# The second attention's weighted sum of values turned round: V stationary, P streaming, and the softmax sums divided by way of memory

### Which function is being tuned?

```
logits = jnp.einsum('btkgd,bTkd->bkgtT', q, k) * ATTN_MULT
logits = MAX_ATTN_VAL * jnp.tanh(logits / MAX_ATTN_VAL)
weights = jax.nn.softmax(jnp.where(m, logits, -1e30), axis=-1)
attn = jnp.einsum('bkgtT,bTkd->btkgd', weights, v)
return attn.reshape(b, t, h * d) @ Wo
```

### Which lines change?

V's high part, V's low part and then again V's high part are the stationary operands, and all 4 x 128 columns of P stream. The result has value columns on partitions and queries along the free axis, as the output projection takes it, and the four transposes are gone. The sums come from two more matmuls with a stationary operand of eight columns of ones, into one bank with the scores. ScalarE copies the sums to SBUF, a transfer spreads row 0 over 64 partitions, VectorE takes the reciprocal of 64 x 8 values, a transfer stores them in a row of memory, and a third one loads this row to all 128 partitions; VectorE multiplies with it. Division and split into high and low part come one step after the scores, the output projection two steps after. The query projection now stands behind the weighted sum in the step, and the output projection before it. The transfers of weight slices are issued one per step among the new ones, and GpSimd takes one slice per step.

```diff
+        den_row = nc.dram_tensor("den_row", (1, D), F32, kind="Internal").ap()
...
-        V = [sb(f"V1{s}", [P, 2, VE], F32R) for s in "hl"]
+        V = [sb(f"V1{s}", [P, 2, E1], F32R) for s in "hl"]
         E = sb("E", [P, W1])
         Ph, Pl = sb("Ph", [P, W1], F32R), sb("Pl", [P, W1], F32R)
-        rden, A = sb("rden1", [P, J1]), sb("A1", [P, J1, E1])
-        AT = [sb(f"AT{s}", [P, 2, J1, P], F32R) for s in "hl"]
+        A = sb("A1", [P, J1, E1])
+        ones, sums = sb("ones", [P, SUMS], F32R), sb("sums", [SUMS, W1])
+        spread, over_sums = sb("spread", [HALF_P, W1 // HALF_P]), sb("over_sums", [P, W1])
+        AT = [sb(f"AT{s}", [P, J1, P], F32R) for s in "hl"]
...
-        psV = ps[:, 5:7, 0:2 * VE].rearrange("p c (j e) -> p c j e", e=VE)
-        psA = ps[:, 5, :]
+        psD = ps[0:SUMS, 4, :]
+        psO = lambda s: ps[:, 5 + s % 2, :]
...
-        plan = {1: [0], 2: [1], 3: [2], 4: [3], 5: [4, 5], 6: [6, 7]}
+        def plan(g, b):
+            if g == G1 - 1:
+                return [(g, SLICES - 1)] if b == 0 else [(G1, b - 1)] if b <= KC else []
+            if b == 0:
+                return [(g, SLICES - 1)] if g else []
+            return [(g + 1, b - 1)]
...
-            for u in range(2):
-                dve.memset(V[0][:, u, E1:VE].bitcast(F32), 1.0).then_inc(S["preset"], 1)
-                dve.memset(V[1][:, u, E1:VE].bitcast(F32), 0.0).then_inc(S["preset"], 1)
+            dve.memset(ones[:].bitcast(F32), 1.0).then_inc(S["preset"], 1)
...
+                load(sp, 1, range(2))
                 sp.wait_ge(w_ffn1_stored, 16 * KC)
-                load(sp, G1, ffn_slices)
-                for a in range(2):
-                    half = t["L1_ffn_bias"][a * D // 2:(a + 1) * D // 2]
-                    sp.dma_start(add_bias[:, a], half.partition_broadcast(P)).then_inc(S["f_bias_loaded"], 16)
+                def body(g, n, b, s, last):
+                    sp.wait_ge(S["sum_out"], s + 1)
+                    need(sp, S["over_stored"], 16 * s)
+                    sp.dma_start(spread[:], sums[0:1, :].rearrange("o (p c) -> o p c", p=HALF_P))\
+                      .then_inc(S["sum_spread"], 16)
+                    sp.wait_ge(S["over_ready"], s + 1)
+                    need(sp, S["over_loaded"], 16 * s)
+                    sp.dma_start(den_row.rearrange("o (p c) -> (o p) c", p=HALF_P), spread[:])\
+                      .then_inc(S["over_stored"], 16)
+                    sp.wait_ge(S["over_stored"], 16 * (s + 1))
+                    need(sp, S["a_ready"], s)
+                    sp.dma_start(over_sums[:], den_row[0].partition_broadcast(P)).then_inc(S["over_loaded"], 16)
+                    at = s + SLICES + 1
+                    if s and at < G1 * SLICES + len(ffn_slices):
+                        load(sp, at // SLICES, [at % SLICES])
...
+                    for group, w in plan(g, b):
+                        pool.wait_ge(S["k_hi"], s + 2)
+                        split_lo(pool, group, group % 2, w)
...
+                def output(s):
+                    g, b = s // B, s % B
+                    if b == 0:
+                        pe.wait_ge(S["w_lo"], (g + 1) * SLICES)
+                    pe.wait_ge(S["at_lo"], s + 1)
+                    need(pe, S["x_added"], s)
+                    for i in range(J1):
+                        j = order(b // 2 % 2)[i]
+                        last = mm3(pe, psY, AT[0][:, i], AT[1][:, i], Wo[g % 2][0][:, j], Wo[g % 2][1][:, j],
                                    i == 0, i == J1 - 1)
-                    return last
+                    last.then_inc(S["y_psum"], 1)
+                def weigh(s, u):
+                    if first_step(s):
+                        pe.wait_ge(S["preset"], 1)
+                    pe.wait_ge(S["p_lo"], s + 1)
+                    pe.matmul(psD, ones[:], Ph[:], start=True, stop=False)
+                    pe.matmul(psD, ones[:], Pl[:], start=False, stop=True).then_inc(S["sum_psum"], 1)
+                    need(pe, S["a_ready"], s - 1)
+                    mm3(pe, psO(s), V[0][:, u], V[1][:, u], Ph[:], Pl[:], True, True).then_inc(S["pv_psum"], 1)
                 def body(g, n, b, s, last_group):
                     u, pp = b % 2, b // 2 % 2
                     pe.wait_ge(S["q_lo"], s + 2 - u)
                     pe.wait_ge(S["k_lo"], s + 1)
+                    need(pe, S["sum_out"], s)
                     mm3(pe, psS, KTh[:], KTl[:], *[x[:, slots(pp), :, u].rearrange("p a h n -> p (a h) n") for x in QT], True, True)\
                         .then_inc(S["s_psum"], 1)
                     if follows(s, 1):
                         n2, b2 = (n, b + 1) if b + 1 < B else (1 - n, 0)
                         pe.wait_ge(S["v_lo"], s + 1)
                         project_kv(n2, b2)
+                    if s >= 2:
+                        output(s - 2)
+                    if follows(s, 1):
+                        turn_k(s + 1)
+                    if first_step(s):
+                        turn_x(6)
+                        turn_x(7)
+                        pe.wait_ge(S["xt_lo"], B)
+                    weigh(s, u)
...
-                        turn_k(s + 1)
                         project_q(n3, pair, half, 1).then_inc(S["q_psum"], 1)
...
-                    pe.wait_ge(S["at_lo"], s + 1)
-                    for j in range(J1):
-                        p = slice(j * P, (j + 1) * P)
-                        last = mm3(pe, psV[:, j // 2, j % 2], Ph[:, p], Pl[:, p], V[0][:, u], V[1][:, u], True, True)
-                    last.then_inc(S["pv_psum"], 1)
-                    n0, pp0 = n if b else 1 - n, (b - 1) % B // 2 % 2
-                    pe.wait_ge(S["x_added"], s + 1)
-                    if b == 1:
-                        pe.wait_ge(S["w_lo"], (g + 1) * SLICES)
-                    if not first_step(s):
-                        output(n0, 1 - u, pp0, (0, 1))
-                    pe.wait_ge(S["a_ready"], s + 2)
-                    for j in range(J1):
-                        last = pe.transpose(psA[:, j * P:(j + 1) * P], A[:, j], ident[:])
-                    last.then_inc(S["at_psum"], 1)
-                    if first_step(s):
-                        pe.sem_inc(S["y_psum"], 1)
-                    else:
-                        output(n0, 1 - u, pp0, (2, 3)).then_inc(S["y_psum"], 1)
...
+                output(STEPS - 2)
+                ffn_turn(3)
                 ffn_product(2)
-                ffn_turn(3)
-                pe.wait_ge(S["at_lo"], STEPS + 1)
-                pe.wait_ge(S["x_added"], STEPS + 1)
-                output(1, 1, 1, range(J1)).then_inc(S["y_psum"], 1)
-                for r in range(4, B):
+                ffn_turn(4)
+                ffn_product(3)
+                output(STEPS - 1)
+                for r in range(5, B):
...
+                def sums_out(s):
+                    act.wait_ge(S["sum_psum"], s + 1)
+                    need(act, S["sum_spread"], 16 * s)
+                    act.activation(sums[:], psD, ACT.Copy).then_inc(S["sum_out"], 1)
+                def turned_high(s):
+                    act.wait_ge(S["a_ready"], s + 1)
+                    need(act, S["y_psum"], s)
+                    act.activation(AT[0][:], A[:], ACT.Copy).then_inc(S["at_hi"], 1)
...
+                    for group, w in plan(g, b):
+                        split_hi(act, group, group % 2, w)
+                    if follows(s, 1):
                         k_high(s + 1)
                     if first_step(s):
                         x_high(6)
                         x_high(7)
+                    sums_out(s)
                     if follows(s, 2):
                         q_high(s + 2, ahead // 2 % 2, ahead % 2)
-                    for w in (ffn_plan if last_group else plan).get(b, []):
-                        split_hi(act, g + 1, 1 - n, w)
+                    if s:
+                        turned_high(s - 1)
                     if s >= STEPS - 3:
                         ffn_high(s - (STEPS - 3))
-                    act.wait_ge(S["at_psum"], s + 1)
-                    act.activation(AT[0][:, u], psA.rearrange("p (j n) -> p j n", j=J1), ACT.Copy).then_inc(S["at_hi"], 1)
...
-                def add(s, b):
-                    dve.wait_ge(S["y_psum"], s)
-                    dve.tensor_tensor(X[:, b], psY, X[:, b], ALU.add).then_inc(S["x_added"], 1)
-                for name in ("at_lo", "a_ready", "x_added"):
-                    dve.sem_inc(S[name], 1)
+                def add(s):
+                    dve.wait_ge(S["y_psum"], s + 1)
+                    dve.tensor_tensor(X[:, s % B], psY, X[:, s % B], ALU.add).then_inc(S["x_added"], 1)
+                def over(s):
+                    dve.wait_ge(S["sum_spread"], 16 * (s + 1))
+                    dve.reciprocal(spread[:], spread[:]).then_inc(S["over_ready"], 1)
+                def normalize(s):
+                    dve.wait_ge(S["pv_psum"], s + 1)
+                    dve.wait_ge(S["over_loaded"], 16 * (s + 1))
```

(160 more changed lines are left out.)

### Where does the old version spend its time?

One profiled execution on the slowest core, in us unless ns is written; L12 is line 12 of the kernel. 1 busy time (PEld: TensorE's weight loads), 2 busy tenths in 40 slices (PEclk: granted clock), 3 DMA queues, 4 the chain that ended last, 5 costly groups with the idle time before them and its releaser, 6 DMA issues.

```text
span 1308.3 us, 19807 instructions
## 1 busy us (share of the span) xinstructions
PE 1187.3 (91%) x7254; PEld 1035.8 (79%) x7254; DVE 993.3 (76%) x1832; ACT 628.5 (48%) x1130; POOL 321.5 (25%) x284
## 2 busy tenths in 40 slices
PE   6699998677859996989689999999999999999998
PEld 6588886466648885677589999999999999999877
DVE  4667775578677886995578788887878878787885
ACT  4477775256411111543356555555555555555541
POOL 2566664576100000000312121120201212011132
PEclk9799999799879998899799999999999999999989
DMA  5000000443100002000301011010111101101001
GB/s 209 1 1 0 0 0 1 121 133 106 39 17 1 0 0 74 13 1 0 109 15 44 25 40 42 25 54 17 34 36 33 50 25 33 38 29 33 25 9 57
DMA packets 23472, 48.74 MB, mean 37 GB/s; under 512 B 2768, under 2 KB 5712, under 8 KB 23392
## 3 DMA queue, kind: packets, MB, share of 16 engines
q1 hardware_dynamic: 20800, 39.22, 9.5%
q0 software_dynamic: 2592, 8.46, 2.3%
HBM read 41.70 MB, written 5.96 MB: 36 GB/s over the span
## 4 chain that ended last, share of the span: by engine, by line
PE 48%; DVE 3%; ACT 1%; DMA 0%; issue 0%; SPq 0%; DVEq 0%
PE ps L31 15%; PE ps L32 15%; PE ps L33 15%; PE ps L1864 2%; PE ps L1800 1%; DMA raw_in<-in_Wqkv 0%; DVE E L2164 0%; DVE stats L2128 0%; DVE X L2075 0%; DVE T L2033 0%; DVE xh L2090 0%; DVE XTl L2095 0%; PE ps L1875 0%; DVE Pl L2174 0%; PE ps L1894 0%
## 5 line engine op out<-in xcount | busy, mean ns | idle before, releaser
L550 POOL TENSOR_TENSOR PTl<-PT,PTh 128x512 fp32r<-128x512 f32 x64 | 82.5, 1290 | 61.7 <-ACT PTh L478 61.7
L2049 DVE TENSOR_TENSOR QT1l<-T,QT1h 128x512 fp32r<-128x512 f32 x64 | 95.9, 1498 | 1.2 <-ACT QT1h L1950 1.2
L2019 ACT ACTIVATE ATh<-ps 128x512 fp32r<-128x512 f32 x64 | 38.4, 599 | 98.8 <-PE ps L1864 98.8
L1944 ACT ACTIVATE SW<-ps 64x512 f32<-64x512 f32 x128 | 75.9, 593 | 18.7 <-DVE T L2033 16.2
L1996 ACT ACTIVATE E<-ps 128x512 f32<-128x512 f32 x64 | 38.3, 598 | 94.1 <-PE ps L33 94.0
L1687 POOL TENSOR_TENSOR Wi0l<-stage,Wi0h 128x768 fp32r<-128x768 f32 (+1 forms) x18 | 31.2, 1736 | 205.3 <-ACT Wi0h L1682 205.3
L1687 POOL TENSOR_TENSOR Wi1l<-stage,Wi1h 128x768 fp32r<-128x768 f32 x16 | 29.7, 1855 | 200.3 <-ACT Wi1h L1682 200.3
L31 PE MATMUL ps<-XTh,Wi0h 128*128 128x256 f32 x256 | 75.9, 296 | 0.0
L1950 ACT ACTIVATE QT1h<-T 128x512 fp32r<-128x512 f32 x64 | 40.4, 631 | 72.5 <-DVE T L2044 72.5
L31 PE MATMUL ps<-XTh,Wi1h 128*128 128x256 f32 x256 | 75.1, 293 | 0.0
L32 PE MATMUL ps<-XTl,Wi0h 128*128 128x256 f32 x256 | 73.1, 286 | 0.0
(11 more groups left out here) (351 smaller groups left out, 4209.9 us busy)
## 6 DMA issues: line engine op xcount, KB each, us to landing
stage<-in_Wqkv SPq DMA_DIRECT2D x30, 384.0 KB, 3.2
stage<-in_Wo SPq DMA_DIRECT2D x28, 256.0 KB, 3.0
ctx_in<-in_ctx SPq DMA_DIRECT2D x8, 256.0 KB, 6.0
X<-in_x SPq DMA_DIRECT2D x1, 2048.0 KB, 11.4
w_down_quantized<-H SPq DMA_DIRECT2D x8, 256.0 KB, 2.1
wdT<-w_down_quantized SPq DMA_DIRECT2D x2, 1024.0 KB, 6.3
out_x<-X SPq DMA_DIRECT2D x8, 256.0 KB, 2.0
wq_in<-in_L_xattn_Wq SPq DMA_DIRECT2D x1, 1024.0 KB, 13.3
```

Source lines behind the costliest of these rows:

```text
L550: pool.tensor_tensor(by_group(PTs[1], g), by_head(PT[:, g % 2]), by_group(PTs[0], g).bitcast(F32), ALU.subtract).then_inc(pt_lo, 1)
L1944: act.activation(SW[to * HF:(to + 1) * HF], psQ(half)[(1 - to) * HF:(2 - to) * HF], ACT.Copy)\
L2019: act.activation(AT[0][:, u], psA.rearrange("p (j n) -> p j n", j=J1), ACT.Copy).then_inc(S["at_hi"], 1)
L2049: dve.tensor_tensor(QT[1][:, at], T[:], QT[0][:, at].bitcast(F32), ALU.subtract)\
```

### How fast was the old version?

| | |
|---|---|
| median of three runs | 1311.87 us (1310.13 to 1312.57) |
| profiled execution | 1310.09 us |
| its span in the profile | 1308.3 us |
| TensorE busy | 1187.3 us, 91% |
| VectorE busy | 993.3 us, 76% |
| ScalarE busy | 628.5 us, 48% |
| GpSimd busy | 321.5 us, 25% |

### What was expected?

The prediction took TensorE to bound the 64 steps: 1312 us, less 41 for matmuls and transposes, plus 6 for stalls and 6 at the program's end, gave 1283 us, with a range of 1266 to 1308.

### Faster or slower?

Run time went down by 0.78%.

The changed kernel takes 1300.25 us (median of 4 runs, 1300.01 to 1302.24), the kernel before 1311.0 us beside it (1308.89 to 1312.57). The ratio is 0.9922, with a 95% interval of 0.9904 to 0.9941: faster by 0.8%, not by the 2.2% forecast.

What follows compares the result with a forecast made beforehand.

Steps and rivals of the forecast that it cites:

- the stalls, put at 6 us: In the 64 steps: VectorE's strict order, now also waiting for transfers, was to give back 6 us.
- Twelve narrow matmuls and four transposes become five wide ones: On TensorE: 1.84 us becomes 1.20, 0.64 less in a step, 41 us in 64 steps; a step of 9.07.
- TensorE goes on setting the step: In the 64 steps: TensorE, busy for all of 100 us before, stays the bound; VectorE would be busy for 89%.
- The small transfers fit behind VectorE's other work, and if they don't they make the kernel slower: Store and load, 4.2 to 6.4 us, mostly fit; over 3.2 each, VectorE's loop gives 1344 us; chance of slower 0.12.
- VectorE keeps nearly the same work, 8.1 us a step: On VectorE in each step: work stays near 8.1 us, busy for 89% of the shorter step.
- The end of the program costs 6 us: After the last step: nothing hides three transfers and the step of delay, about 6 us more.

### Why the prediction missed: the stalls, put at 6 us

**The main cause.** The turned weighted sum does save what it should on TensorE: 0.65 us in a step. With the rotary product of the later queries (T) put back ahead of the bias addition on VectorE, and nothing else altered in the changed kernel, a step took 9.06 us instead of 9.71, and the kernel 1275.99 us. The change as made also moved that product behind the bias addition. ScalarE's queue holds, before and after, tanh, then a swap that needs the product, then the exponential. So the exponential waited for a product that it does not use, and the chain from the start of tanh to the end of the low part of P grew from 3.38 to 4.47 us. TensorE has only about 4.1 us of other work in that place, so it waits, and a step is 9.45 us, 0.39 more than it could be. This is 24 us of the time: 1300.25 as made, 1275.99 with the product back, and 1278.34 with only the swap taken out from ahead of the exponential.

The Trainium skill, "Perfetto Trace Analysis", section "Tensor Engine Instruction (MATMUL, LD_WEIGHTS)", says of the other engines: "ACT/DVE/GPSIMD are strict FIFO". The trace agrees: the bias was added at 908.70, and the exponential began at 909.83, behind the swap.

**Point by point.**

- *Twelve narrow matmuls and four transposes become five wide ones, 0.64 us less in a step, a step of 9.07 us: right.* Wherever TensorE waited for nothing, the step was 9.06 or 9.07.
- *TensorE goes on setting the step, and stalls cost 6 us: this step failed.* I took VectorE's busy share (it would be 89%) for the measure of the danger. VectorE was at 74%, and the stall was 24 us, four times as large as allowed for: a chain through ScalarE and VectorE set the step in TensorE's place. A share can't show it; the order of two operations in the queue does, and it stands in the diff. The place of the product was the one thing in the diff that I read over.
- *The small transfers fit behind VectorE's other work, and if they don't they make the kernel slower: the first half was right, the second did not come about.* The store took 1.7 us and the load 3.7, together 5.4 where I allowed 4.2 to 6.4. So the load, issued at 908.51, landed at about 912.2, and the multiplication began at 913.97. With the transfers and the reciprocal left out a step is 9.45 us as well. The Trainium skill, "DMA: Bandwidth & Descriptors", section "Anatomy of one DMA — SWDGE (gpsimd) path", gives about 2.0 us as the fixed part of a transfer, for those that GpSimd issues; the 2 KB transfers here, issued from SyncE's queue, land in 1.7 us.
- *VectorE keeps nearly the same work, 8.1 us a step: wrong, without harm.* It fell to 7.0 (74.30 of 100 us, times 9.45), mostly because one operation that GpSimd had held up (the low part of the queries) is held up less; the last section has the times.
- *The end of the program costs 6 us: too low.* From the tanh of the last step to the end it took 42.5 us instead of 33.7, 8.8 more. By the profile of the kernel without the transfers (39.5 us) they are about 3 of that: 1.4 us of a longer wait and 1.6 of a lower clock behind it, 0.57 of full speed for 4 us instead of 1.00. The medians of the two kernels, 1300.25 and 1299.9 us, do not confirm these 3 us. The rest is put down to the output projection of the step before the last, which now falls there too, and to the order of the operations there; neither was tried. The first steps cost another 2.9 us, which I had left out; there too TensorE waited longer and its granted clock fell (0.53 from 660 to 665 us, against 1.00 before).

From the start of the fourth step's tanh to the last one, the kernel with the product put back is 42.5 us shorter than the kernel before, and the changed kernel gives 23.1 of that back. With the two ends, the spans of the profiled executions add up: 1308.3 - 42.5 + 23.1 + 2.9 + 8.8 = 1300.6, against 1300.5. The measured 1300 lies inside the range that I gave, 1266 to 1308, as 1276 does; it does so by luck, for I had not foreseen this wait, and what was left of the gain is 0.8% and not 2.2%.

### What carries over to other kernels?

When a change moves matmuls about, compare the order of every other queue line by line, and for each operation that passed another ask which chain it now stands in. An operation for a later step costs nothing in an engine's idle time. Where the one that the bottleneck waits for stands behind it, it lengthens that chain, and on two engines if a second one has to wait for it in turn. A chain through engines that are busy for 74% and 62% of the time can still set the pace: read it from one group of matmuls to the next, and hold its length against the work that TensorE has meanwhile.

### What did the runs show of the hardware?

In these traces the low part of the queries, a VectorE operation with both operands in SBUF, ends about 0.55 us after GpSimd when it starts while GpSimd splits a weight slice in SBUF. Before, it met such a split in most steps: in 44 of 64 it took 1.3 to 2.2 us. The first fence has GpSimd and the second VectorE, in the timeline of the kernel before:

```profile
906.78 1.83 POOL L1687 TENSOR_TENSOR Wi0l<-stage,Wi0h 128x768 fp32r<-128x768 f32 x1 [26.26 <-ACT Wi0h L1682]
```

```profile
907.04 2.12 DVE L2049 TENSOR_TENSOR QT1l<-T,QT1h 128x512 fp32r<-128x512 f32 x1
```

The operation takes 0.68 us when GpSimd is idle. In the changed kernel GpSimd runs from 903.56 to 905.52, and the two VectorE operations that start in that time and read one operand from PSUM take 0.68 each as ever; the low part of the queries starts near GpSimd's end and takes 0.95:

```profile
903.93 0.68 DVE L2113 TENSOR_TENSOR X<-ps,X 128x512 f32<-128x512 f32 x1
904.52 0.68 DVE L2125 TENSOR_TENSOR A<-ps,over_sums 128x512 f32<-128x512 f32 x1
905.12 0.95 DVE L2087 TENSOR_TENSOR QT1l<-T,QT1h 128x512 fp32r<-128x512 f32 x1
```

Its mean over the 64 steps fell from 1498 ns to 806. So the split now starts 1.56 us ahead of the operation, where it was 0.26, and is nearly done or done when the operation comes. That the meeting is the cause was read from these times, and not tried by a run of its own.
